# A graph layer on one core: in hop 1, one operand of VectorE's large products is moved to PSUM

## The diff under test

In hop 1, tiles of VectorE that were in SBUF get a place in PSUM, in the banks of the transposes (`psT`) and of the projections (`psP`), which hop 1 does not use otherwise, but for the last bank of `psT`. These are the type mask `typ`, the score's first term `fa`, the product `via` before each sum, the root and mean columns, the copies of `iota_r`, `first_end` and of the two seam rows, the partial sums `part`, and ScalarE's results `ex` and `decay`. Three copies and a memset are added once, between the hops. Hop 0 stays as it was.

```diff
...
 
         seam_row = counts[:, 0:WE]
         seam_x = counts[:, WE:WE + C]
-        first_A = counts[:, WE + C:WE + C + R]
         last_row = totals[:, 0:WE]
         earlier = starts[:, 0:P]
         not_earlier = starts[:, P:2 * P]
...
         kept_rd, kept_rs, kept_iota = keep[:, 0:K], keep[:, K:2 * K], keep[:, 2 * K:2 * K + R]
         kept_m, kept_r, kept_t = (keep[0:PN, 2 * K + R + n * KN:2 * K + R + (n + 1) * KN] for n in range(3))
         assert T + 2 * K + R + 3 * KN <= 512
+
+
+        flatT = psT[:, :, :].rearrange("p n x -> p (n x)")
+        held = flatT[:, 0:K * C].rearrange("p (k c) -> p k c", c=C)
+        held_A = flatT[:, 0:K * R].rearrange("p (k r) -> p k r", r=R)
+        held_typ = flatT[:, K * R:2 * K * R].rearrange("p (k r) -> p k r", r=R)
+        held_part = flatT[:, 1024 - CO - 1:1024]
+        small = flatT[:, 1024:1536]
+        held_end, small = small[:, 0:T], small[:, T:]
+        held_rd, held_rs, held_mean, held_iota, held_first, held_last = (
+            small[:, a:a + n] for a, n in ((0, K), (K, K), (2 * K, K), (3 * K, R), (3 * K + R, R), (3 * K + 2 * R, R)))
+        held_ex = psP[:, 1, 512 - 2 * K:512].rearrange("p (n k) -> p n k", n=2)
+        held_decay = psP[:, :, :].rearrange("p n x -> p (n x)")[:, 0:CO * (K + 1)].rearrange("p (c k) -> p c k", k=K + 1)
+        assert K * C <= 1024 - CO - 1 and 3 * K + 3 * R + T <= 512 and CO * (K + 1) <= 1024 - 2 * K
 
         s_src = sem("heads_loaded")
         s_dst = sem("tails_loaded")
...
 
                 def chunk(j, b, static, i, nodes=h == 0, columns=h == 0, h=h, nr=nr, r0=r0, e0=e0):
                     act.wait_ge(s_dl, e0 + j + 1)
-                    sc_.activation(ex[:, :, :], dl[:, :, :], ACT.Exp).then_inc(s_exp, 1)
+                    ex_, decay_ = (ex[:, :, :], decay) if h == 0 else (held_ex, held_decay)
+                    sc_.activation(ex_, dl[:, :, :], ACT.Exp).then_inc(s_exp, 1)
                     act.wait_ge(s_exp, h * NCH + j + 1)
-                    sc_.copy(decay[:, :, 1:K + 1], ex[:, 0:1, :].to_broadcast([P, CO, K])).then_inc(s_ex, 1)
+                    sc_.copy(decay_[:, :, 1:K + 1], ex_[:, 0:1, :].to_broadcast([P, CO, K])).then_inc(s_ex, 1)
                     if h == 0:
                         if not static:
                             act.wait_ge(s_xst[b], 16 * i)
...
             def finish(h, K0, b, rowsH, rowsX, root, pr, agg, meanwhile, free, stored=True, i=0, kept=False):
 
                 vv = v[:, 0:K0, :]
-                rd_, rs_ = (kept_rd, kept_rs) if kept else (rd, rs)
-                link(ve.tensor_tensor(vv, agg, wide(rd_[:, 0:K0], K0), ALU.mult))
-                ve.tensor_tensor(vv, vv, rowsH[:, :, 0:C], ALU.add).then_inc(s_sq, 1)
+                rd_, rs_ = (kept_rd, kept_rs) if kept else (rd, rs) if h == 0 else (held_rd, held_rs)
+                via, mean_ = (vv, mean) if h == 0 else (held[:, 0:K0, :], held_mean)
+                link(ve.tensor_tensor(via, agg, wide(rd_[:, 0:K0], K0), ALU.mult))
+                ve.tensor_tensor(vv, via, rowsH[:, :, 0:C], ALU.add).then_inc(s_sq, 1)
                 if h == 0:
                     free()
                 meanwhile[0]()
...
                     if K0 == 1:
                         dve.wait_ge(s_out, pr)
                 else:
-                    link(ve.tensor_tensor(vv, vv, wide(rs[:, 0:K0], K0), ALU.mult))
-                    link(ve.tensor_tensor(vv, vv, rowsX, ALU.add))
+                    link(ve.tensor_tensor(via, vv, wide(rs_[:, 0:K0], K0), ALU.mult))
+                    link(ve.tensor_tensor(vv, via, rowsX, ALU.add))
                     free()
 
-                    link(ve.tensor_reduce(mean[:, 0:K0], vv, AX.X, ALU.add))
-                    link(ve.tensor_scalar(mean[:, 0:K0], mean[:, 0:K0], 1.0 / C, None, ALU.mult))
-                    ve.tensor_tensor(vv, vv, wide(mean[:, 0:K0], K0), ALU.subtract).then_inc(s_sq, 1)
+                    link(ve.tensor_reduce(mean_[:, 0:K0], vv, AX.X, ALU.add))
+                    link(ve.tensor_scalar(mean_[:, 0:K0], mean_[:, 0:K0], 1.0 / C, None, ALU.mult))
+                    ve.tensor_tensor(vv, vv, wide(mean_[:, 0:K0], K0), ALU.subtract).then_inc(s_sq, 1)
                     meanwhile[1]()
                     dve.wait_ge(s_sqd, root + 2)
                     link(ve.tensor_reduce(ss[:, 0:K0], sq[:, 0:K0, :], AX.X, ALU.add))
                     ve.tensor_scalar(ss[:, 0:K0], ss[:, 0:K0], 1.0 / C, 1e-5, ALU.mult, ALU.add).then_inc(s_ask, 1)
                     dve.wait_ge(s_rt, root + 2)
-                    link(ve.reciprocal(rs[:, 0:K0], rs[:, 0:K0]))
-                    link(ve.tensor_tensor(rowO[:, b, 0:K0, 0:C], vv, wide(rs[:, 0:K0], K0), ALU.mult))
+                    link(ve.reciprocal(rs_[:, 0:K0], rs[:, 0:K0]))
+                    link(ve.tensor_tensor(rowO[:, b, 0:K0, 0:C], vv, wide(rs_[:, 0:K0], K0), ALU.mult))
 
             def nothing():
                 pass
...
                         take_rows(taking[0], psX)
                     if look:
                         hots(*look)
-                    iota_, end_, rd_ = (kept_iota, kept_end, kept_rd) if kept else (iota_r, first_end, rd)
-                    link(ve.tensor_tensor(typ[:, :, :], iota_[:, :].unsqueeze(1).to_broadcast([P, K, R]),
+                    iota_, end_, rd_ = ((kept_iota, kept_end, kept_rd) if kept else (iota_r, first_end, rd) if h == 0 else
+                                        (held_iota, held_end, held_rd))
+                    typ_, ex_, decay_, part_ = (typ, ex, decay, part) if h == 0 else (held_typ, held_ex, held_decay, held_part)
+                    link(ve.tensor_tensor(typ_[:, :, :], iota_[:, :].unsqueeze(1).to_broadcast([P, K, R]),
                                           wide(type_f[:, cc], K, R), ALU.is_equal))
                     if h == 0:
                         dve.wait_ge(s_gat[b], 16 * 2 * K * (i + 1))
                         link(ve.tensor_tensor(sc[:, :, :], H[:, :, A0:A0 + R], Tl[:, :, B0:B0 + R], ALU.add))
                     else:
 
-                        fa, la = (cap[:, n * R:(n + 1) * R, :].rearrange("p r k -> p k r") for n in range(2))
-                        last_A = last_row[:, A0:A0 + R]
-                        link(ve.tensor_tensor(fa, first_A.unsqueeze(1).to_broadcast([P, K, R]), wide(in_first[:, cc], K, R), ALU.mult))
-                        link(ve.tensor_tensor(la, last_A.unsqueeze(1).to_broadcast([P, K, R]), wide(in_last[:, cc], K, R), ALU.mult))
+                        fa, la = held_A, cap[:, 0:R, :].rearrange("p r k -> p k r")
+                        link(ve.tensor_tensor(fa, held_first.unsqueeze(1).to_broadcast([P, K, R]), wide(in_first[:, cc], K, R), ALU.mult))
+                        link(ve.tensor_tensor(la, held_last.unsqueeze(1).to_broadcast([P, K, R]), wide(in_last[:, cc], K, R), ALU.mult))
                         link(ve.tensor_tensor(fa, fa, la, ALU.add))
                         link(ve.tensor_tensor(fa, fa, AE[:, :, cc].rearrange("p r k -> p k r"), ALU.add))
                         dve.wait_ge(s_gat[b], 16 * K * (2 * NP2 + i + 1))
                         dve.wait_ge(s_hl[b], 32 * (i + 1))
                         link(ve.tensor_tensor(sc[:, :, :], fa,
                                               Tl[:, :, B0:B0 + R], ALU.add))
-                    link(ve.tensor_tensor(sc[:, :, :], sc[:, :, :], typ[:, :, :], ALU.mult))
+                    link(ve.tensor_tensor(sc[:, :, :], sc[:, :, :], typ_[:, :, :], ALU.mult))
                     link(ve.tensor_reduce(e1[:, :], sc[:, :, :], AX.X, ALU.add))
                     link(ve.scalar_tensor_tensor(e2[:, :], e1[:, :], 0.2, e1[:, :], ALU.mult, ALU.max))
 
...
                     link(ve.tensor_copy(XI[:, :, 0], S[:, :, K]))
                     dve.wait_ge(s_ex, x0 + j + 1)
                     link(ve.tensor_tensor(XI[:, :, 1:K + 1], Tl[:, :, 0:CO].rearrange("p k c -> p c k"),
-                                          ex[:, 1:2, :].to_broadcast([P, CO, K]), ALU.mult))
-                    link(ve.tensor_tensor_scan(S[:, :, :].rearrange("p c k -> p (c k)"), decay[:, :, :].rearrange("p c k -> p (c k)"),
+                                          ex_[:, 1:2, :].to_broadcast([P, CO, K]), ALU.mult))
+                    link(ve.tensor_tensor_scan(S[:, :, :].rearrange("p c k -> p (c k)"), decay_[:, :, :].rearrange("p c k -> p (c k)"),
                                                XI[:, :, :].rearrange("p c k -> p (c k)"), 0.0, ALU.mult, ALU.add))
                     link(ve.reciprocal(rd_[:, :], S[:, C, 1:K + 1]))
                     if h == 1 and not (static and i == 0):
...
                             keep_A(j - 2, b)
                         fe = end_[:, cc]
                         link(ve.tensor_tensor(cap[:, :, :], SM[:, :, 1:K + 1], fe.unsqueeze(1).to_broadcast([P, CO + 1, K]), ALU.mult))
-                        link(ve.tensor_reduce(part[:, :], cap[:, :, :], AX.X, ALU.add))
```

(11 more changed lines are left out.)

## The computation

```python
def _agg(ent, rel, head, tail, etype, fc_w, fc_b):
    a_input = concatenate([ent[head], ent[tail]], axis=-1)
    e_input = sum((a_input @ fc_w.T + fc_b) * rel[etype], axis=-1)
    e = leaky_relu(e_input, 0.2)
    m = segment_max(e, head)
    exp_e = exp(e - m[head])
    denom = segment_sum(exp_e, head)
    alpha = exp_e / denom[head]
    return segment_sum(ent[tail] * alpha[:, None], head) + ent

ent = x
for _ in range(2):                       # hop 0 and hop 1
    ent = _agg(ent, rel, head, tail, etype, fc_w, fc_b)
    ent = ent / maximum(norm(ent), 1e-12)
out = layernorm(x + ent)
```

## Baseline

| | before |
|---|---|
| time, median of 3 runs (us) | 2853.51 (2852.88 to 2862.67) |
| the profiled execution's own time (us) | 2860.35 |
| its span in the trace (us) | 2858.4 |
| busy over the span: VectorE, GpSimd, TensorE, ScalarE (us) | 1851.2, 1723.3, 980.1, 898.2 |
| busy from 2000 to 2400 us (hop 1): VectorE, GpSimd, TensorE, ScalarE (us) | 283.57, 318.30, 158.44, 58.07 |
| L1430, product with `kept_end` in PSUM (hop 0) and with `first_end` in SBUF (hop 1), mean of one (ns) | 1111 and 1114 |

### One profiled run, no edit

The page is one execution under the profiler, slowest core; times in us unless marked ns, Lnnn a source line. Parts: engine busy times, 40 slices in busy tenths (PEclk is TensorE's granted clock), DMA queues, the critical chain, the costliest instruction groups (busy, mean ns, idle before and its releaser), DMA issues. The chain is left out here.

```text
span 2858.4 us, 20561 instructions
## 1 busy us (share of the span) xinstructions
PE 980.1 (34%) x3413; PEld 610.1 (21%) x3413; DVE 1851.2 (65%) x3725; ACT 898.2 (31%) x1592; POOL 1723.3 (60%) x1607
## 2 busy tenths in 40 slices
PE   6465013213321333133322534444333344344300
PEld 5354001101110111011111323222222223222200
DVE  9999635446544564465536668877667667766753
ACT  3233136446544564365541212111111111111111
POOL 1000574575557545655564447777777777777776
PEclk9999999999999999999999655656665666656555
DMA  5344333334334433344342233222222222222210
GB/s 140 96 131 119 72 79 99 100 89 122 102 99 103 112 103 97 85 125 107 94 115 89 69 113 89 83 86 81 59 83 87 73 65 85 80 60 70 61 44 13
DMA packets 92081, 255.90 MB, mean 90 GB/s; under 512 B 32117, under 2 KB 39318, under 8 KB 92042
## 3 DMA queue, kind: packets, MB, share of 16 engines
q1 hardware_dynamic: 39859, 183.42, 21.0%
q0 software_dynamic: 50368, 71.78, 11.4%
q10 hardware_dynamic: 1815, 0.27, 0.1%
HBM read 157.80 MB, written 102.23 MB: 91 GB/s over the span
## 5 line engine op out<-in xcount | busy, mean ns | idle before, releaser
L588 POOL DMA_INDIRECT area<-rows,gi x1176 | 1252.2, 1065 | 668.1 <-issue 365.9
L636 POOL DMA_INDIRECT out<-area,place x392 | 456.3, 1164 | 119.5 <-issue 119.5
L787 PE MATMUL psR<-area,row_t 128*98 128x512 f16 (+1 forms) x896 | 296.1, 495 | 483.2 <-DVE area L1242 254.2
L770 PE MATMUL psR<-area 128*128 128x392 f16 x392 | 198.2, 506 | 645.8 <-issue 400.4
L915 ACT ACTIVATE area<-iota_h,half_hi 128x392 f16<-128x392 f16 x392 | 239.7, 611 | 123.8 <-issue 122.3
L787 PEld LDWEIGHTS psR<-area,row_t 128*98 128x98 f16 x896 | 139.7, 171 | 634.4 <-issue 354.4
L956 ACT ACTIVATE area<-area 128x896 f32<-128x896 f32 x84 | 79.4, 946 | 578.2 <-DVE area L1323 425.7
L693 PE MATMUL psP<-V,vT 128*125 128x80 f32 (+2 forms) x794 | 183.0, 423 | 168.0 <-issue 89.1
L914 ACT ACTIVATE area<-iota_h,half_lo 128x128 f16<-128x128 f16 x392 | 153.6, 392 | 248.6 <-issue 195.1
L796 PE MATMUL psT<-ones,area 98*128 98x1 f32 x700 | 152.6, 352 | 175.3 <-DVE area L1242 96.7
L693 PEld LDWEIGHTS psP<-V,vT 128*125 128x125 f32 (+2 forms) x794 | 172.4, 330 | 186.4 <-issue 125.0
(11 more groups left out here) (289 smaller groups left out, 2181.2 us busy)
## 6 DMA issues: line engine op xcount, KB each, us to landing
rows<-area SPq DMA_DIRECT2D x50, 787.5 KB
area<-tail_digits SPq DMA_DIRECT2D x28, 896.0 KB
rows<-area SPq DMA_DIRECT2D x28, 735.0 KB
area<-rows SPq DMA_DIRECT2D x28, 735.0 KB
area<-rows SPq DMA_DIRECT2D x25, 787.5 KB
area<-rows,gi POOLq DMA_INDIRECT x1176
head_xs<-area SPq DMA_DIRECT2D x28, 448.0 KB
area<-head_xs SPq DMA_DIRECT2D x28, 448.0 KB
```

Source lines behind the costliest of these rows:

```text
L588: pool.indirect_dma_start(out=to[:, b, k, 0:tab.shape[1]], out_offset=None, in_=tab, in_offset=bass.IndirectOffsetOnAxis(ap=gi[:, b, n, k: ...
L636: pool.indirect_dma_start(out=out, out_offset=bass.IndirectOffsetOnAxis(ap=place[:, b, k:k + 1].bitcast(U32), axis=0), in_=rowO[:, b, k, 0 ...
L770: te.matmul(psC, sign_lo[:, (s0 + k) % KS, :], sign_hi[:, (s0 + k) % KS, :], start=static and t0 + k == 0, stop=True, skip_group_check=True)
L787: te.matmul(psR[g % 2][0:HH, 0:w], row_t[:, n, c, :], hot_lo[:, c, 4 * g * P:4 * g * P + w], start=c == 0 and n == 0, stop=c == HB - 1 and ...
```

## Measured

Change in run time: +8.0%.

| | before | after |
|---|---|---|
| time, median (us) | 2858.53 (2849.67 to 2865.84, 10 runs) | 3085.4 (3078.14 to 3097.88, 9 runs) |
| span of the profiled execution (us) | 2858.4 | 3087.1 |
| GpSimd busy, VectorE busy (us) | 1723.3, 1851.2 | 1568.8, 1837.3 |

The ratio is 1.0799, 95% interval 1.0778 to 1.0819: the change makes the kernel 8% slower. Executions of the changed kernel with a mean granted clock of TensorE of 0.58 and of 0.79 took the same time (3085.4 and 3084.79 us), so the clock is not what made the difference.

What follows compares the result with a forecast made beforehand. The prediction took GpSimd's gathers and writes in hop 1 to bound the kernel: 41.8 us per chunk falling to 36.4, 5.3 us over about 26 chunks saving 138 us, giving 2715 us, range 2692 to 2760.

Steps and rivals of the forecast that it cites:

- GpSimd's own part: Hop 1, per chunk: 14 gathers, 14 writes and about 1 us of remaining delay need 36.4 us of GpSimd instead of 41.8.
- the gain of a chunk: Hop 1: each full chunk was to get 5.3 us shorter once VectorE's large products read an operand from PSUM.
- GpSimd stays the slower and VectorE's wait shrinks to about 3 us: Hop 1, per chunk: VectorE needs 33.7 us against GpSimd's 36.4, so VectorE's wait for its buffers falls from 8.15 us.
- That delay, which the change was priced to remove: Hop 1: gathers starting beside VectorE products of two SBUF operands take 2.14 us; an undisturbed write takes 0.98 us.
- The strongest way to the other side: Hop 1: PSUM operands lengthen VectorE's chain over 8.15 us per chunk; it paces at about 43 us, 2885 us total; slower 0.02.
- forecast gain: Hop 1: 5.3 us over about 26 full chunks, 138 us in all; the last two chunks' writes gain nothing.

## Afterwards

### Why the prediction was wrong

- **GpSimd's own part was sized right.** Forecast were 0.95 us for a gather and 0.98 for a write once VectorE no longer reads two SBUF operands, and 36.4 us for a chunk's 28. Measured were 0.965 and 0.988 us, and a run of 35.4 us (2281.52 to 2316.93). (By its own 41.8 and 36.4 us the gain of a chunk is 5.4 us, not 5.3, which changes nothing here.) VectorE's products did not get longer with PSUM operands either, as forecast: the sum with the rows of `H` took 1.091 us with `via` in PSUM and 1.092 us before.

- **The step that failed: "GpSimd stays the slower and VectorE's wait shrinks to about 3 us".** It compared the lengths of two engines and put nothing down for TensorE, without a reason. In hop 1 TensorE looks up the rows that GpSimd is to gather: its 28 small f32 products give VectorE the row numbers, VectorE makes the indices, and GpSimd gathers by them. Before the change this chain ended well ahead of GpSimd's need: indices made at 2321.1 us were used from 2351.1 us on. After it, TensorE's sums took 33.2 us instead of 13.4 (medians), and a chunk became one long loop: GpSimd runs for 35.4 us, VectorE gets TensorE's sums 4.3 us after its last write and has the next indices 11.1 us later, GpSimd starts 1.05 us after that; together 51.85 us, where GpSimd alone needed 41.6 us before. VectorE's wait of 8.15 us for its buffers did not shrink to 3 us but became, in that chunk, one of 13.18 us for the sums and of another 5.5 us for the look-up products behind them. 9.9 us more in each of the 23 to 25 chunks with a look-up make 228 to 248 us; the kernel lost 227.

- **The main cause: GpSimd's unbroken stream of indirect DMAs holds TensorE up.** With issues every 1.25 to 1.29 us and nothing between them, the sums took 33.2 us (median), and ended, as a rule, some 4 us after GpSimd had run out of indices, with VectorE and ScalarE long idle. With GpSimd made to wait before its writes until the sums were done, all else as changed, the kernel took 2817.93 us instead of 3085.4 (0.9911 of the kernel before, against 1.0799). With a memset behind each DMA, so that they came every 1.99 us, the sums took 6.2 us in every chunk. Before the change VectorE's SBUF products had delayed GpSimd (a mean of 1.18 us for one instead of 0.98). That delay, which the change was priced to remove, is what let TensorE through in 13.4 us: in 17 of 21 chunks its sums were done within a DMA that had been delayed to between 1.79 and 1.98 us.

- **The strongest way to the other side was named wrongly.** The prediction said that operands in PSUM would make VectorE's chain longer. They did not, and PSUM is not what held TensorE: in both of the kernels just told of, all those operands stayed in PSUM, and the sums took 21.9 and 6.2 us. Nor is it the rows that the writes move: with all writes issued and no row moved the sums still took 32.1 us, and the kernel 1.0693 of before.

- **How much of the forecast gain is there.** With the wait in front of the writes a chunk takes 40.7 us, some 5.0 of them GpSimd's wait for TensorE; without it 35.7 us would be left, near the forecast 36.4. The kernel is then 0.9% faster than before (ratio 0.9911, interval 0.9895 to 0.9928), not 5%, since the sums and the stream still have to take turns.

- **The sign was in the trace before.** The price lay in hop 0 of the old kernel, where GpSimd also gathers in unbroken runs. Two rows of the same products of TensorE, each with the row behind it, the first pair in a run of gathers, the second pair while GpSimd was idle (926.24 + 0.94 to 946.22 us):

```profile
868.12 3.27 PE L693 MATMUL psP<-V,vT 128*128 128x80 f32 x14 [6.42 <-issue]
887.28 0.51 PE L770 MATMUL psR<-area 128*128 128x392 f16 x1 [15.89 <-remote]
...
935.45 3.27 PE L693 MATMUL psP<-V,vT 128*128 128x80 f32 x14 [0.67 <-ACT vT L872]
938.94 0.50 PE L770 MATMUL psR<-area 128*128 128x392 f16 x1 [0.22 <-issue]
```

The same 14 products are followed by the next after 19.2 us in the one place and 3.5 us in the other. The mark "remote" points to a wait for something else, but that was not what held TensorE: the drain, the instruction after which the 14 products are known to be done, lasted from 868.18 to 887.08 us in the first place, and from 935.51 to 938.74 us in the second. Rows of TensorE with equal durations and very unequal idle time behind them were there to be read.

- **What stays open** is what in the chip TensorE and GpSimd's issuing have in common. The runs show that what counts is how closely the issues follow each other, neither the rows that the writes move nor the operands in PSUM; they do not show which part is shared, at which pace between 1.29 and 1.99 us TensorE comes free, nor whether the pace or the length of the single pause decides. Putting two of VectorE's SBUF products back (2937.19 us) left every other chunk from 2000 us on with sums of around 40 us, and shows only that two delays of 1 us in a chunk do not do.

### What to carry to other kernels

A delay that one engine causes another can be the space in which a third one works: before it is removed, follow what the freed engine will do at its full rate, and whose work it feeds on. Where GpSimd issues indirect DMAs back to back, price TensorE's work beside them from the idle time behind its rows, not from their durations, and let its results be needed late, or give GpSimd a wait for them. Here a wait of 5 us in a chunk for the engine that set the pace was worth some 250 us (from 1.0799 to 0.9911 of the kernel before).

### What the runs showed of the hardware that was not expected

- Beside indirect DMAs issued every 1.25 to 1.29 us by GpSimd, 28 f32 products of TensorE with their loads took 33.2 us (median); beside ones issued every 1.99 us, 6.2 us.
- TensorE's work did not end with GpSimd's last DMA instruction of a run but later: the drain open at that time ended 2.3 to 4.2 us after it in 21 chunks after the change (4.1 us in the chunk shown), and 4.0 us after it in the chunk shown of the kernel that holds its writes back.
- Before the change the drain of TensorE's sums ended, in 17 of 21 chunks, within an indirect DMA of GpSimd that took 1.79 to 1.98 us instead of about 0.98.
- The granted clock of TensorE does not tell the cases apart: it was 0.58 from 2000 to 2400 us after the change, and 0.58 from 2200 to 2600 us with the memsets, with sums of 33.2 and 6.2 us. Both are means, mostly at the lower of its two levels, 1.2 GHz.
